# Masking product to GpSimd and weight-transpose evacuation to ScalarE in a fused two-layer kernel

## The chip, the cores and the metric

The kernel runs on the 8 cores of one Trainium2 chip. Each core does the same program on its own 2,048 of the 16,384 token rows, with no exchange between cores. The metric is the device time of the slowest core, in microseconds.

## What is computed

The reference takes x of 4 x 4096 tokens with 4,096 features, and applies two residual layers, each followed by a layer norm without gain or shift:

```python
bm = mask.reshape(Nb, 32, Kb, 32).sum(axis=(1, 3)) > 0      # 32x32 blocks
w  = weight * bm (expanded)                                # block-masked weight
x  = layernorm(x + (x @ w.T + bias))                       # layer 0
# layer 1: dense weight, plus a top-2 router over 8 LoRA experts of rank 16
probs = softmax(x @ Wr.T); w = normalised top-2 of probs
lora  = einsum(x @ A, w, Bm) * 2.0
x  = layernorm(x + (x @ Wb.T + bias + lora))
```

## The kernel before

The 2,048 rows of a core are worked in three chunks of 768, 768 and 512 rows. For each chunk the rows are loaded as bf16 (`xnat`), transposed on TensorE into `x1t`, and passed through layer 0, layer norm and router, layer 1, and the final layer norm with the output.

`layer_pass(L, c, nt, ...)` walks over 16 column groups (`nci`) of 256 output columns. For each group `nci_matmuls` takes the `nt` row tiles (6, 6 and 4) in turn: one matmul of the bias row (L444), 32 matmuls over the contraction (L449), and in layer 1 one more for the LoRA part (L458). They go into one of two PSUM buffers `pmm`, from which DVE adds the result to `xnat` (L469) and takes the layer-norm statistics (L473).

The weights for a group come in two ways. In chunk 0 they are made: for each of two subtiles of 128 weight rows, `gen_subtile` loads 128 x 4096 values as bf16 into `wstg[sl]` by a DMA on the GpSimd queue (L93 is the line of every DMA issue); in layer 0 the subtile is multiplied in place by the block mask in `q2full`, broadcast over 32 columns (L383, on DVE). `gen_transposes` then takes it through TensorE in four batches of eight transposes (L404), each batch into one of two PSUM buffers `pT`, and each batch is copied into `wtb[slw]` (L417, on DVE). `tpool_take` makes TensorE wait until the buffer's last reader is done. Then the group's bias row is loaded into the last row of `wtb` by a DMA on the GpSimd queue, the matmuls start, and SyncE writes the finished `wtb` to `wts` in HBM. In chunks 1 and 2 `wtb` is read back from `wts` and nothing is transposed.

The mask comes from `maskpipe`: a DMA on the GpSimd queue into `mstg`, a reduction over 32 columns on DVE (L326), a small matmul (L338), a comparison (L345), another small matmul (L352) and a copy into `q2full` (L359). Four of these run ahead of layer 0; behind the matmuls of group n of chunk 0 come those for subtiles 2n+4 and 2n+5.

Each engine runs its instructions in the order in which the program writes them, each `@block.<engine>` function behind the one before. Semaphores count: `sT` TensorE, `sV` DVE, `sC` ScalarE; every DMA has one of its own pool. In the GpSimd queue the order for group n of chunk 0 is: load of subtile 2n (waits until the transposes of the subtile two back, which used the same `wstg`, are done), load of subtile 2n+1, bias row, and the two mask loads (each waits for the reduction two back). ScalarE has no work in a layer pass: it does the square root (L616) and the application of the layer norm (L664, or L647 with the output) and the router's exponential (L703).

Of the kernel before, what the change touches and what calls it, by code (L numbers as in the profile page):

```python
# [14 lines left out]
AF = mybir.ActivationFunctionType  # L15
# [24 lines left out]
def build_program(t_core, chunk_sizes):  # L40
# [33 lines left out]
    with contextlib.ExitStack() as st:  # L74
        sem = lambda name: Sem(st, nc, name)
# [6 lines left out]
        sT = sem("sT")  # L82
        sV = sem("sV")
        sC = sem("sC")
        gidx = [0]
        hidx = [0]

# [17 lines left out]
        def sdma(q, dst, src):  # L105
# [49 lines left out]
        pT = [psum("pT0", [128, 1024], BF16), psum("pT1", [128, 1024], BF16)]  # L155
# [6 lines left out]
        block = st.enter_context(nc.Block())  # L162

        state = {
            "pt_free": [0, 0],
            "pt_i": 0,
            "wstg_free": [None, None],
            "mstg_free": [0, 0],
# [18 lines left out]
        def tpool_take(t):  # L187
            k = state["pt_i"] % 2
            state["pt_i"] += 1
            if state["pt_free"][k]:  # L190
                t.wait_ge(sV.h, state["pt_free"][k])
            return k

        gres = [None]
# [27 lines left out]
        tv = sT.n  # L222

        @block.vector
        def _(v, tv=tv):
            v.wait_ge(sT.h, tv)
            sV.inc(v.tensor_copy(wrt[:, :], pT[0][:, 0:KT * E]))
        state["pt_free"][0] = sV.n
        wrt_done = sV.n

        gres = [None]
# [6 lines left out]
        for gp in range(4):  # L238
            @block.tensor
            def _(t, gp=gp, am_s=am_s, am_v=am_v):  # L240
                if gp == 0:
                    t.wait_ge(am_s.h, am_v)
                k = tpool_take(t)
                mm = None
                for j in range(8):
                    kt = gp * 8 + j
                    mm = t.transpose(pT[k][:, j * 128:(j + 1) * 128],
                                     wstg[1][:, kt * 128:(kt + 1) * 128],
                                     ident[:, :])
                sT.inc(mm)  # L250
            tv = sT.n
            kk = (state["pt_i"] - 1) % 2

            @block.vector
            def _(v, gp=gp, tv=tv, kk=kk):
                v.wait_ge(sT.h, tv)
                sV.inc(v.tensor_copy(at[:, gp * 1024:(gp + 1) * 1024],
                                     pT[kk][:, :]))
            state["pt_free"][kk] = sV.n
        at_done = sV.n  # L260

        for e in range(E):
# [10 lines left out]
        for gp in range(4):  # L273
            @block.tensor
            def _(t, gp=gp, bw=bmfb_waits):
                if gp == 0:
                    for s, vv in bw:
                        t.wait_ge(s.h, vv)
                k = tpool_take(t)
                mm = None  # L280
                for j in range(8):
                    ot = gp * 8 + j
                    mm = t.transpose(pT[k][:, j * 128:(j + 1) * 128],
                                     wstg[0][:, ot * 128:(ot + 1) * 128],
                                     ident[:, :])
                sT.inc(mm)
            tv = sT.n
            kk = (state["pt_i"] - 1) % 2

            @block.vector  # L290
            def _(v, gp=gp, tv=tv, kk=kk):
                v.wait_ge(sT.h, tv)
                sV.inc(v.tensor_scalar(bmft[:, gp * 1024:(gp + 1) * 1024],
                                       pT[kk][:, :], 2.0, None, ALU.mult))
            state["pt_free"][kk] = sV.n
        smalls_done_T = sT.n

        state["wstg_free"] = [(sT, smalls_done_T), (sT, smalls_done_T)]
# [66 lines left out]
        def gen_subtile(L, ntt):  # L365
            sl = ntt % 2
            wsrc = w0 if L == 0 else wb
            fw = state["wstg_free"][sl]
            gres = [None]

            @block.gpsimd
            def _(g, ntt=ntt, sl=sl, wsrc=wsrc, fw=fw):
                if fw is not None:
                    g.wait_ge(fw[0].h, fw[1])
                gres[0] = gdma(g, wstg[sl][:, :],
                               wsrc[ntt * 128:(ntt + 1) * 128, :])
            gs, gv = gres[0]
            if L == 0:
                @block.vector
                def _(v, ntt=ntt, sl=sl, gs=gs, gv=gv, q2v=q2_ready[ntt]):  # L380
                    v.wait_ge(gs.h, gv)
                    v.wait_ge(sV.h, q2v)
                    sV.inc(v.tensor_tensor(  # L383
                        wstg[sl][:, :].rearrange("p (kb j) -> p kb j", j=32),
                        wstg[sl][:, :].rearrange("p (kb j) -> p kb j", j=32),
                        q2full[:, ntt * 128:(ntt + 1) * 128]
                        .unsqueeze(2).broadcast_to([128, 128, 32]),
                        ALU.mult))
                return (sV, sV.n)
            return (gs, gv)  # L390

        def gen_transposes(nci, sub, ready):
            sl2 = (nci * 2 + sub) % 2
            slw = nci % 2
            for gp in range(4):
                @block.tensor
                def _(t, gp=gp, sl2=sl2, ready=ready):
                    if gp == 0:
                        t.wait_ge(ready[0].h, ready[1])
                    k = tpool_take(t)  # L400
                    mm = None
                    for j in range(8):
                        kt = gp * 8 + j
                        mm = t.transpose(pT[k][:, j * 128:(j + 1) * 128],  # L404
                                         wstg[sl2][:, kt * 128:(kt + 1) * 128],
                                         ident[:, :])
                    sT.inc(mm)
                tv = sT.n
                kk = (state["pt_i"] - 1) % 2

                @block.vector
                def _(v, gp=gp, sub=sub, tv=tv, kk=kk, slw=slw,
                      scrw=state["wtb_scrw"][slw]):
                    v.wait_ge(sT.h, tv)
                    if scrw is not None:
                        v.wait_ge(scrw[0].h, scrw[1])
                    sV.inc(v.tensor_copy(  # L417
                        wtb[slw][:, :].rearrange("p (kt n) -> p kt n", n=NCW)
                        [:, gp * 8:(gp + 1) * 8, sub * 128:sub * 128 + 128],
                        pT[kk][:, :].rearrange("p (j n) -> p j n", n=128)))  # L420
                state["pt_free"][kk] = sV.n
            state["wstg_free"][sl2] = (sT, sT.n)
            return sV.n

        def nci_matmuls(L, nci, nt, lora, wt_ready, extra_t_waits=(),
                        lora_gate=None):
# [52 lines left out]
        def layer_pass(L, c, nt, lora, lora_gate=None):  # L479
# [3 lines left out]
            for nci in range(NNC):  # L483
                sl = nci % 2
                if c == 0:
# [10 lines left out]
                    def _(g, nci=nci, sl=sl, bsrc=bsrc,  # L496
# [6 lines left out]
                        if wfw is not None:  # L503
# [4 lines left out]
                    bias_rdy = gres[0]  # L508
                    ev_last = subs[-1]
                    nci_matmuls(L, nci, nt, lora, bias_rdy,  # L510
                                extra_t_waits=[(sV, ev_last)],
                                lora_gate=lora_gate)
                    hres = [None]

                    @block.sync
                    def _(sy, L=L, nci=nci, sl=sl, ev=ev_last,
                          br=bias_rdy):
                        sy.wait_ge(sV.h, ev)
                        sy.wait_ge(br[0].h, br[1])
                        hres[0] = hdma(  # L520
                            sy, wts[L, nci, :, :, :].transpose([1, 0, 2]),
                            wtb[sl][:, :].rearrange("p (kt n) -> p kt n",
                                                    n=NCW))
# [28 lines left out]
        def transpose_tile(i, waits):  # L552
            for gp in range(4):
                @block.tensor
                def _(t, i=i, gp=gp, waits=tuple(waits)):
                    if gp == 0:
                        for s, vv in waits:
                            t.wait_ge(s.h, vv)
                    k = tpool_take(t)
                    mm = None  # L560
                    for j in range(8):
                        kt = gp * 8 + j
                        mm = t.transpose(  # L563
                            pT[k][:, j * 128:(j + 1) * 128],
                            xnat[:, i * D + kt * 128:i * D + (kt + 1) * 128],
                            ident[:, :])
                    sT.inc(mm)
                tv = sT.n
                kk = (state["pt_i"] - 1) % 2

                @block.vector
                def _(v, i=i, gp=gp, tv=tv, kk=kk):
                    v.wait_ge(sT.h, tv)
                    sV.inc(v.tensor_copy(  # L574
                        x1t[:, :].rearrange("p (kt t) -> p kt t", t=maxchunk)
                        [:, gp * 8:(gp + 1) * 8, i * 128:(i + 1) * 128],
                        pT[kk][:, :].rearrange("p (j t) -> p j t", t=128)))
                state["pt_free"][kk] = sV.n
            return sV.n

        def input_chunk(c, t0, nt):
# [297 lines left out]
```

## Time and profile before

| | us |
|---|---|
| median of 3 runs | 3383.21 |
| lowest, highest | 3379.64, 3447.7 |
| the profiled execution | 3383.59 |
| its span on the slowest core (core 7) | 3382.1 |
| spans of the 8 cores | 3354.7 to 3382.1 |

The profile is of core 7. Busy time counts the work of an engine, not its waiting. PE is TensorE's matmuls, PEld its weight loads, DVE is VectorE, ACT ScalarE, POOL GpSimd, SP SyncE; a q behind a name is the engine's queue, where it issues DMAs. PEclk or granted clock is the share of 2.4 GHz that TensorE was given; 0.50 is the level of 1.2 GHz. A row of the busy time by stretch has the stretch, its length, then busy time and instructions of PE, PEld, DVE, ACT and POOL, and at the end the granted clock, the busy share of the DMA engines and GB/s. A row of a timeline has start, length, engine, line and instruction, and in brackets how long the engine sat idle before it and what ended that; xN means N instructions in one row.

### The profile page before, as it was taken

What the parts mean: (1) busy time and instruction counts of PE and PEld (TensorE: products, weight loads), DVE (VectorE), ACT (ScalarE), POOL (GpSimd) and SP (SyncE); (2) the same over time, 40 slices, a digit from 0 to 9 for tenths busy, and PEclk for the clock granted to TensorE, in tenths of its full rate; (3) what the DMA queues carried; (4) which work ended last, traced back from release to release, by engine and by line L of the source; (5) the groups of instructions that cost most, each with busy time, mean ns of one, the idle gap of its engine ahead of it and who ended that gap; (6) DMA issues with size and microseconds to landing.
All of it is one profiled execution on the core that took longest, in us unless ns stands there. A gap on an engine that the chain in (4) does not pass through costs nothing.

```text
span 3382.1 us, 49326 instructions; the slowest of 8 cores (3354.7 to 3382.1 us)
## 1 busy us (share of the span) xinstructions
PE 2410.8 (71%) x21109; PEld 1950.0 (58%) x21109; DVE 1069.0 (32%) x1861; ACT 314.5 (9%) x256; POOL 90.7 (3%) x158
## 2 busy tenths in 40 slices
PE   1456565565663588988639999469999289949991
PEld 1345444444543477777528888348888168837881
DVE  1554544545453233233222222222222122232220
ACT  0000000000003100000250000320000520030005
POOL 2000000000000000000000000000000000000000
PEclk9677767676776799999869999679999699969995
DMA  9746464646540265665662333103233645413442
GB/s 103 148 98 128 96 124 93 116 102 115 113 96 7 51 138 124 146 143 121 174 168 78 103 104 82 48 1 104 83 99 98 174 134 146 137 52 96 137 129 99
DMA packets 264257, 364.00 MB, mean 108 GB/s; under 512 B 38626, under 2 KB 173794, under 8 KB 249570
## 3 DMA queue, kind: packets, MB, share of 16 engines
q0 software_dynamic: 50224, 119.63, 21.9%
q1 hardware_dynamic: 204602, 207.66, 21.8%
q10 hardware_dynamic: 9216, 33.56, 2.7%
q8 instruction: 170, 2.79, 0.3%
q14 instruction: 45, 0.37, 0.0%
HBM read 377.69 MB, written 102.76 MB: 142 GB/s over the span
## 4 chain that ended last, share of the span: by engine, by line
PE 68%; DVE 13%; ACT 7%; DMA 5%; issue 4%; DVEq 0%; POOL 0%; ACTq 0%; SPq 0%; POOLq 0%
PE pmm L449 56%; DVE wstg L383 4%; DVE bs2t L326 4%; PE pT L404 4%; PE pmm L444 3%; DVE wtb L417 3%; DMA out<-outstg 2%; PE pT L563 2%; ACT xnat L664 2%; ACT L647 1%; ACT outstg L647 1%; DMA xnat<-xin 1%; ACT L616 1%; PE pH L804 1%; DMA mstg<-mask 1%
## 5 line engine op out<-in xcount | busy, mean ns | idle before, releaser
L449 PE MATMUL pmm<-wtb,x1t 128*128 128x256 bf16 x16384 | 1914.2, 276 | 0.0
L449 PEld LDWEIGHTS pmm<-wtb,x1t 128*128 128x128 bf16 x16384 | 1578.6, 99 | 256.4 <-issue 3.6
L469 DVE SCALAR_TENSOR_TENSOR xnat<-pmm,xnat 128x256 bf16<-128x256 f32 x512 | 217.6, 425 | 1578.6 <-PE pmm L458 790.1
L563 PE MATMUL pT<-ident,xnat 128*128 128x128 bf16 x1024 | 108.2, 285 | 326.6 <-ACT xnat L664 143.3
L404 PE MATMUL pT<-ident,wstg 128*128 128x128 bf16 x2048 | 193.1, 262 | 201.9 <-DVE wstg L383 168.6
L616 ACT ACT_TABLE_LOAD x32 | 41.1, 1283 | 2894.8 <-DVE vpe L609 2887.6
L404 PEld LDWEIGHTS pT<-ident,wstg 128*128 128x128 bf16 x2048 | 161.0, 118 | 232.2 <-issue 223.1
L563 PEld LDWEIGHTS pT<-ident,xnat 128*128 128x128 bf16 x1024 | 91.2, 129 | 343.5 <-issue 341.0
L473 DVE BATCH_NORM_STATS2 bnbt<-xnat 128x6 f32<-128x256 bf16 x512 | 218.7, 427 | 52.8
L417 DVE COPY wtb<-pT 128x1024 bf16<-128x1024 bf16 x256 | 170.8, 688 | 87.7 <-PE pT L404 86.9
L444 PE MATMUL pmm<-wtb,ones 1*128 1x256 bf16 x512 | 143.3, 280 | 42.0 <-DVE wtb L417 39.9
L326 DVE TENSOR_REDUCE bs2t<-mstg 128x128 f32<-128x4096 bf16 x32 | 141.0, 4408 | 3.6 <-DMA mstg<-mask 3.3
L338 PE MATMUL pQ<-bs2t,e4tf 128*4 128x128 f32 x64 | 18.7, 395 | 173.2 <-DVE bs2t L326 173.2
L383 DVE TENSOR_TENSOR wstg<-wstg,q2full 128x4096 bf16<-128x4096 bf16 x32 | 141.3, 4415 | 0.8 <-DMA wstg<-w 0.6
L574 DVE COPY x1t<-pT 128x1024 bf16<-128x1024 bf16 x128 | 87.5, 691 | 145.5 <-PE pT L563 145.4
L444 PEld LDWEIGHTS pmm<-wtb,ones 1*128 1x128 bf16 x512 | 46.5, 91 | 149.2 <-issue 149.2
L338 PEld LDWEIGHTS pQ<-bs2t,e4tf 128*4 128x4 f32 x64 | 3.7, 83 | 179.7 <-issue 179.7
L647 ACT ACT_TABLE_LOAD x64 | 82.1, 1283 | 43.6 <-ACT outstg L647 20.7
L647 ACT ACTIVATE outstg<-xnat,nmb,rstd 128x1024 f32<-128x1024 bf16 x64 | 79.6, 1243 | 0.8
L623 DVE RECIPROCAL rstd<-stdt 128x1 f32<-128x1 f32 x32 | 5.2, 164 | 210.2 <-ACT stdt L616 210.2
L458 PE MATMUL pmm<-bmft,g_t 128*128 128x256 bf16 x256 | 69.8, 273 | 0.0
L664 ACT ACTIVATE xnat<-xnat,nmb,rstd 128x4096 bf16<-128x4096 bf16 x16 | 60.8, 3802 | 0.2
(57 smaller groups left out, 379.7 us busy)
## 6 DMA issues: line engine op xcount, KB each, us to landing
wts<-wtb SPq DMA_DIRECT2D x32, 2112.0 KB, 16.4
mstg<-mask POOLq DMA_DIRECT2D x32, 1024.0 KB, 9.7
wstg<-w POOLq DMA_DIRECT2D x32, 1024.0 KB, 9.3
wstg<-wb POOLq DMA_DIRECT2D x32, 1024.0 KB, 10.0
out<-outstg ACTq DMA_DIRECT2D x64, 512.0 KB, 4.1
xnat<-xin POOLq DMA_DIRECT2D x16, 1024.0 KB, 11.1
wstg<-am POOLq DMA_DIRECT2D x1, 1024.0 KB, 10.9
wstg<-bm POOLq DMA_DIRECT2D x8, 128.0 KB, 11.7
```

The lines of the kernel that those rows point to most:

```text
L326: sV.inc(v.tensor_reduce(bs2t[sl][:, :].unsqueeze(2), mstg[sl][:, :].rearrange("p (kb j) -> p kb j", j=32), AX, ALU.add))
L383: sV.inc(v.tensor_tensor(wstg[sl][:, :].rearrange("p (kb j) -> p kb j", j=32), wstg[sl][:, :].rearrange("p (kb j) -> p kb j", j=32), q2ful ...
L404: mm = t.transpose(pT[k][:, j * 128:(j + 1) * 128], wstg[sl2][:, kt * 128:(kt + 1) * 128], ident[:, :])
L417: sV.inc(v.tensor_copy(wtb[slw][:, :].rearrange("p (kt n) -> p kt n", n=NCW) [:, gp * 8:(gp + 1) * 8, sub * 128:sub * 128 + 128], pT[kk][: ...
L444: t.matmul(pmm[bk][:, 0:NCW], ones1[0:1, :], wtb[sl][0:1, KT * NCW:KT * NCW + NCW], start=True, stop=False)
L449: mm = t.matmul(pmm[bk][:, 0:NCW], x1t[:, kt * maxchunk + i * 128: kt * maxchunk + (i + 1) * 128], wtb[sl][:, kt * NCW:(kt + 1) * NCW], st ...
L469: sV.inc(v.scalar_tensor_tensor(sl_ap, pmm[bk][:, 0:NCW], 1.0, sl_ap, ALU.mult, ALU.add))
L473: sV.inc(v.bn_stats(bnbt[:, i * 96 + nci * 6:i * 96 + (nci + 1) * 6], sl_ap))
L563: mm = t.transpose(pT[k][:, j * 128:(j + 1) * 128], xnat[:, i * D + kt * 128:i * D + (kt + 1) * 128], ident[:, :])
L574: sV.inc(v.tensor_copy(x1t[:, :].rearrange("p (kt t) -> p kt t", t=maxchunk) [:, gp * 8:(gp + 1) * 8, i * 128:(i + 1) * 128], pT[kk][:, :] ...
L647: sC.inc(sc.activation(ob[:, :], xnat[:, i * D + qt * 1024:i * D + (qt + 1) * 1024], AF.Identity, bias=nmb[iset][:, 0:1], scale=rstd[iset] ...
L664: sC.inc(sc.activation(xnat[:, i * D:(i + 1) * D], xnat[:, i * D:(i + 1) * D], AF.Identity, bias=nmb[iset][:, 0:1], scale=rstd[iset][:, 0:1]))
```

## The change

Two operations of chunk 0 move to other engines. The masking product of layer 0 (L383) goes from DVE to GpSimd and counts a new semaphore `sP`; it stands in the GpSimd queue directly behind the load of its own subtile and ahead of the load of the next. The copies of the transposed weights out of `pT` (L417), in both layers, go from DVE to ScalarE, as an activation with the function Identity, and count `sC`. The waits follow: TensorE waits for `sP` before the transposes of a layer-0 subtile and for `sC` before a group's matmuls, SyncE for `sC` before the write to `wts`, and `pt_free` keeps the semaphore with the value, since the two `pT` buffers are now read by DVE (for `x1t`) and by ScalarE (for `wtb`). The operands, shapes and the order of TensorE's and DVE's other work stay.

```diff
         def tpool_take(t):
             k = state["pt_i"] % 2
             state["pt_i"] += 1
-            if state["pt_free"][k]:
-                t.wait_ge(sV.h, state["pt_free"][k])
+            pf = state["pt_free"][k]
+            if pf is not None:
+                t.wait_ge(pf[0].h, pf[1])
             return k
...
             if L == 0:
-                @block.vector
-                def _(v, ntt=ntt, sl=sl, gs=gs, gv=gv, q2v=q2_ready[ntt]):
-                    v.wait_ge(gs.h, gv)
-                    v.wait_ge(sV.h, q2v)
-                    sV.inc(v.tensor_tensor(
+                @block.gpsimd
+                def _(g, ntt=ntt, sl=sl, gs=gs, gv=gv, q2v=q2_ready[ntt]):
+                    g.wait_ge(gs.h, gv)
+                    g.wait_ge(sV.h, q2v)
+                    sP.inc(g.tensor_tensor(
                         wstg[sl][:, :].rearrange("p (kb j) -> p kb j", j=32),
                         wstg[sl][:, :].rearrange("p (kb j) -> p kb j", j=32),
                         q2full[:, ntt * 128:(ntt + 1) * 128]
                         .unsqueeze(2).broadcast_to([128, 128, 32]),
                         ALU.mult))
-                return (sV, sV.n)
+                return (sP, sP.n)
...
-                @block.vector
-                def _(v, gp=gp, sub=sub, tv=tv, kk=kk, slw=slw,
+                @block.scalar
+                def _(sc, gp=gp, sub=sub, tv=tv, kk=kk, slw=slw,
                       scrw=state["wtb_scrw"][slw]):
-                    v.wait_ge(sT.h, tv)
+                    sc.wait_ge(sT.h, tv)
                     if scrw is not None:
-                        v.wait_ge(scrw[0].h, scrw[1])
-                    sV.inc(v.tensor_copy(
+                        sc.wait_ge(scrw[0].h, scrw[1])
+                    sC.inc(sc.activation(
                         wtb[slw][:, :].rearrange("p (kt n) -> p kt n", n=NCW)
                         [:, gp * 8:(gp + 1) * 8, sub * 128:sub * 128 + 128],
-                        pT[kk][:, :].rearrange("p (j n) -> p j n", n=128)))
-                state["pt_free"][kk] = sV.n
+                        pT[kk][:, :].rearrange("p (j n) -> p j n", n=128),
+                        AF.Identity))
+                state["pt_free"][kk] = (sC, sC.n)
             state["wstg_free"][sl2] = (sT, sT.n)
-            return sV.n
+            return sC.n
...
                     nci_matmuls(L, nci, nt, lora, bias_rdy,
-                                extra_t_waits=[(sV, ev_last)],
+                                extra_t_waits=[(sC, ev_last)],
...
-                        sy.wait_ge(sV.h, ev)
+                        sy.wait_ge(sC.h, ev)
```

## Rows read from the trace of the kernel before

**Rows 1.** The page: busy time of each engine; the chain that ended last, by line.

```profile
PE 2410.8 (71%) x21109; PEld 1950.0 (58%) x21109; DVE 1069.0 (32%) x1861; ACT 314.5 (9%) x256; POOL 90.7 (3%) x158
...
PE pmm L449 56%; DVE wstg L383 4%; DVE bs2t L326 4%; PE pT L404 4%; PE pmm L444 3%; DVE wtb L417 3%; DMA out<-outstg 2%; PE pT L563 2%; ACT xnat L664 2%; ACT L647 1%; ACT outstg L647 1%; DMA xnat<-xin 1%; ACT L616 1%; PE pH L804 1%; DMA mstg<-mask 1%
```

**Rows 2.** Busy time by stretch, layers 0 and 1 of chunk 0 and one transpose phase.

```profile
134.00:1003.00 869.00, 512.18 (x4080) 401.47 (x4081) 440.83 (x424) 0.00 (x0) 38.78 (x74) 0.72 0.55 110
...
1154.00:1635.00 481.00, 432.97 (x4090) 355.12 (x4088) 158.63 (x309) 0.00 (x0) 23.63 (x45) 0.99 0.60 134
...
534.45:553.96 19.51, 7.46 (x65) 6.39 (x65) 14.39 (x11) 0.00 (x0) 1.06 (x3) 0.50 0.70 118
```

**Rows 3.** Timeline of layer 0, a group of chunk 0: start us, length us, engine, line.

```profile
534.17 0.26 PE L352 MATMUL pQ<-bm4t,e4b 4*128 4x128 bf16 x1 [0.53 <-DVE bm4t L345]
...
539.41 1.86 PE L404 MATMUL pT<-ident,wstg 128*128 128x128 bf16 x16 [4.98 <-DVE wstg L383]
540.60 0.69 DVE L417 COPY wtb<-pT 128x1024 bf16<-128x1024 bf16 x1 [1.44 <-PE pT L404]
...
552.91 0.69 DVE L417 COPY wtb<-pT 128x1024 bf16<-128x1024 bf16 x1 [0.16 <-PE pT L404]
...
553.96 0.37 PE L444 MATMUL pmm<-wtb,ones 1*128 1x256 bf16 x1 [1.23 <-DVE wtb L417]
...
554.25 5.66 PE L449 MATMUL pmm<-wtb,x1t 128*128 128x256 bf16 x32
...
592.08 0.26 PE L352 MATMUL pQ<-bm4t,e4b 4*128 4x128 bf16 x1 [0.54 <-DVE bm4t L345]
```

**Rows 4.** Timeline of the first group of layer 0, chunk 0.

```profile
134.01 4.43 DVE L383 TENSOR_TENSOR wstg<-wstg,q2full 128x4096 bf16<-128x4096 bf16 x1 [0.58 <-DMA wstg<-w]
...
152.56 0.37 PE L444 MATMUL pmm<-wtb,ones 1*128 1x256 bf16 x1 [1.05 <-DVE wtb L417]
```

**Rows 5.** Timeline of layer 1, two groups of chunk 0.

```profile
1280.28 1.06 PE L404 MATMUL pT<-ident,wstg 128*128 128x128 bf16 x16
...
1286.45 1.29 DVE L417 COPY wtb<-pT 128x1024 bf16<-128x1024 bf16 x2 [0.33 <-PE pT L404]
...
1288.10 0.26 PE L444 MATMUL pmm<-wtb,ones 1*128 1x256 bf16 x1 [1.23 <-DVE wtb L417]
...
1288.30 3.67 PE L449 MATMUL pmm<-wtb,x1t 128*128 128x256 bf16 x32
...
1319.34 5.33 PE L449 MATMUL pmm<-wtb,x1t 128*128 128x256 bf16 x32
```

**Rows 6.** ScalarE by line and form: count, busy us, mean ns, idle before.

```profile
L647 ACT ACT_TABLE_LOAD x64 | 82.1, 1283 | 43.6 <-ACT outstg L647 20.7 <-DVE nmb L625 11.5 <-DMA out<-outstg 11.4
L647 ACT ACTIVATE outstg<-xnat,nmb,rstd 128x1024 f32<-128x1024 bf16 x64 | 79.6, 1243 | 0.8
L664 ACT ACTIVATE xnat<-xnat,nmb,rstd 128x4096 bf16<-128x4096 bf16 x16 | 60.8, 3802 | 0.2
L616 ACT ACT_TABLE_LOAD x32 | 41.1, 1283 | 2894.8 <-DVE vpe L609 2887.6 <-ACT outstg L647 7.2
...
L616 ACT ACTIVATE stdt<-vpe 128x1 f32<-128x1 f32 x32 | 6.5, 204 | 0.4
```

**Rows 7.** Timeline of ScalarE in the output part of chunk 0.

```profile
1666.29 1.28 ACT L647 ACT_TABLE_LOAD   x1 [0.49 <-ACT outstg L647]
1667.59 1.24 ACT L647 ACTIVATE outstg<-xnat,nmb,rstd 128x1024 f32<-128x1024 bf16 x1
1668.91 0.34 ACTq L93 DMA_DIRECT2D out<-outstg  x1
1669.28 1.28 ACT L647 ACT_TABLE_LOAD   x1 [0.45 <-ACT outstg L647]
```

**Rows 8.** DMA issues, 100 to 1000 us: KB each, median us to landing.

```profile
wstg<-w POOLq DMA_DIRECT2D x32, 1024.0 KB, 9.3
...
wtb<-ba POOLq DMA_DIRECT2D x16, 0.5 KB, 9.1
```

More of the change, by code:

```diff
@@ L84, in build_program @@
         sC = sem("sC")
+        sP = sem("sP")
         gidx = [0]
@@ L164, in build_program @@
         state = {
-            "pt_free": [0, 0],
+            "pt_free": [None, None],
             "pt_i": 0,
@@ L227, in _ @@
             sV.inc(v.tensor_copy(wrt[:, :], pT[0][:, 0:KT * E]))
-        state["pt_free"][0] = sV.n
+        state["pt_free"][0] = (sV, sV.n)
         wrt_done = sV.n
@@ L258, in _ @@
                                      pT[kk][:, :]))
-            state["pt_free"][kk] = sV.n
+            state["pt_free"][kk] = (sV, sV.n)
         at_done = sV.n
@@ L294, in _ @@
                                        pT[kk][:, :], 2.0, None, ALU.mult))
-            state["pt_free"][kk] = sV.n
+            state["pt_free"][kk] = (sV, sV.n)
         smalls_done_T = sT.n
@@ L409, in gen_transposes @@
                 kk = (state["pt_i"] - 1) % 2
-                @block.vector
-                def _(v, gp=gp, sub=sub, tv=tv, kk=kk, slw=slw,
+                @block.scalar
+                def _(sc, gp=gp, sub=sub, tv=tv, kk=kk, slw=slw,
                       scrw=state["wtb_scrw"][slw]):
-                    v.wait_ge(sT.h, tv)
+                    sc.wait_ge(sT.h, tv)
                     if scrw is not None:
-                        v.wait_ge(scrw[0].h, scrw[1])
-                    sV.inc(v.tensor_copy(
+                        sc.wait_ge(scrw[0].h, scrw[1])
+                    sC.inc(sc.activation(
                         wtb[slw][:, :].rearrange("p (kt n) -> p kt n", n=NCW)
                         [:, gp * 8:(gp + 1) * 8, sub * 128:sub * 128 + 128],
-                        pT[kk][:, :].rearrange("p (j n) -> p j n", n=128)))
-                state["pt_free"][kk] = sV.n
+                        pT[kk][:, :].rearrange("p (j n) -> p j n", n=128),
+                        AF.Identity))
+                state["pt_free"][kk] = (sC, sC.n)
             state["wstg_free"][sl2] = (sT, sT.n)
-            return sV.n
+            return sC.n
         def nci_matmuls(L, nci, nt, lora, wt_ready, extra_t_waits=(),
@@ L577, in _ @@
                         pT[kk][:, :].rearrange("p (j t) -> p j t", t=128)))
-                state["pt_free"][kk] = sV.n
+                state["pt_free"][kk] = (sV, sV.n)
             return sV.n
```

## The prediction

> **What bounds the kernel now.** I read the page first (busy time, then the chain that ended last), then the busy time of each engine by stage, then the timeline of one column group in each of the two stages that the change touches, and last the ScalarE rows by form, because the change gives ScalarE work that it never had.
>
> TensorE is busy 71% of the span, and the chain that ended last is PE work at L449 for 56%; the two operations that the change moves, `wstg` at L383 and `wtb` at L417, hold 4% and 3% of it [rows 1]. The change touches only chunk 0. There are two stages there: layer 0, 134 to 1003 us, where PE is busy 512 of 869 us at a granted clock of 0.72, and layer 1, 1154 to 1635 us, where it is busy 433 of 481 us at 0.99 [rows 2]. Each has 16 column groups (nci). A group is three things in a row on PE: a transpose phase T (eight batches of eight transposes through two PSUM buffers, each evacuated by L417), a matmul phase M, and in layer 0 the small matmuls of the mask pipeline, which wait for two reductions on DVE.
>
> In layer 0, T runs from the end of the last mask matmul (534.17 + 0.26 = 534.43) to the first matmul of M at 553.96: 19.5 us [rows 3]. PE works little in it: it waits for the product at L383 (4.4 us a time, [rows 4]), then transposes and copies four batches, and again. In layer 1 nothing is multiplied, and T is 1280.28 to 1288.10, 7.8 us [rows 5]. There the last copies (two in 1.29 us) pace PE.
>
> **Removed.** DVE loses 32 products of 4.4 us and 256 copies of 0.69 us. It gives back only what lies in T, and only if the engines that take them are not slower.
>
> **The copies on ScalarE: the step that decides.** In the trace of before ScalarE has 256 instructions [rows 1], and half are not ACTIVATE: L647 has 64 ACTIVATE and 64 ACT_TABLE_LOAD, L616 32 and 32, and the same holds for the 16 of L664 and the 16 of L703 [rows 6]. Even L647, four times the same function behind itself, loads its table each time: load at 1666.29, next load at 1669.28 [rows 7]. Every `@block.scalar` function of this program gets a load of 1.283 us in front of its ACTIVATE, and it starts only after that function's wait. `gen_transposes` opens one such function for each batch. So I expect 256 new loads with the 256 new ACTIVATE.
>
> What one evacuation takes on ScalarE, c: the load 1.283, 0.01 to the ACTIVATE, the ACTIVATE, and the gap to the next load. The ACTIVATE reads 1,024 columns. From L664 (3.802 us for 4,096) and L647 (1.243 for 1,024) the slope is 2.559 / 3,072 = 0.833 ns a column, 0.853 us for 1,024; with the 0.204 of the one-column L616 as the fixed part that is 1.06, while L647 with its two per-partition operands is the upper end, 1.24 [rows 6]. No row shows a PSUM input here; I take 1.06, since the new form has neither operand. The gap: L647's DMA issue begins 0.08 us after the ACTIVATE's end (1668.91 against 1667.59 + 1.24), and the load follows it; I take 0.08. So c = 1.283 + 0.01 + 1.06 + 0.08 = 2.43 us. Lower end 2.34 (no gap), upper end 3.1 (the cadence of L647, 2.99, with a little for waits) [rows 7]. DVE did it in 0.69.
>
> The Trainium skill ("ScalarE activation tables: per-element evaluation and per-set limits", Table sets in the compiler and the runtime) says the loads are placed block by block; the trace agrees, 64 for 64 at L647. Its page "ScalarE: Activation LUTs" (What ACT_TABLE_LOAD costs) says that a switch costs a drain of about 1.38 us besides the 1.283; by it c would be about 3.8, by the row 0.01 us lies between load and ACTIVATE. That is a rival below.
>
> PE fills the other buffer in 1.2 us at most, less than c, so T becomes: first batch, eight evacuations, and the step to M. Layer 0: 1.19 (539.41 to 540.60) + 8 x 2.43 + 0.36 (last copy's end 553.60 to 553.96) = 21.0 us against 19.5, so +1.5 [rows 3]; ScalarE loses all that taking the product off the path gives (2 x 4.4). Over groups 1 to 15: 15 x 1.5 = +22 us. Layer 1: 0.7 for the first batch, for the clock is high, + 19.4 + 0.36 = 20.5 against 7.8: +12.7, times 16 = +203 us. ScalarE was idle here, so nothing else waits for it; PE, in order, does, and M behind it.
>
> **The clock.** In T of layer 0 the granted clock was 0.50, that is 1.2 GHz, with PE busy 7.46 of 19.51 us, and the first 32 matmuls behind it took 5.66 us; in layer 1, after a short T, they took 3.67, and 5.33 in 4 groups of 16, of which one stands in the rows [rows 2, 3, 5]. With T at 20 us in layer 1 I expect the slow first block in all 16: 12 x (5.66 - 3.67) = +24 us. In layer 0 it is paid already.
>
> **The product on GpSimd.** No row shows a POOL product of this size. Lower end: DVE's 4.4 us. What it may take before it counts follows from the queue. POOL now runs, for each subtile, issue, landing (9.3 us), product; the next issue stands behind the product, then come the bias DMA and two mask DMAs, each issue some 0.55 us (POOL's 158 instructions take 90.7 us in all) [rows 1, 8]. The prefetch of the second subtile, of the bias row and of the masks is thus behind the product, where before only DMA issues stood. POOL's own round is 2 x (0.55 + 9.3 + x) + 1.6 = 21.3 + 2x; PE's is T 21.0 + M and masks 38.4 (553.96 to the end of the next group's last mask matmul, 592.08 + 0.26) = 59.4 [rows 3]. So x is hidden behind M and the masks up to 19 us. Between 4.4 and 19 I take the geometric middle, 9.1. The mask DMAs wait, as before, for reductions that end behind M, and have a whole M to land.
>
> The Trainium skill ("GPSIMD Engine Reference", Performance versus the Vector engine) gives 1.96 times the Vector engine's time for a tensor_tensor, which would be 8.7 us, an estimate; no run here shows it, and the sum would be 1 us less.
>
> Only group 0 has no M to hide it. The product starts at 134.0, as now [rows 4]; x, issue and landing 9.9, x again, then T1: 1.19 + 4c + 0.36 = 11.3. M starts at 134.0 + 9.1 + 9.9 + 9.1 + 11.3 = 173.4 against 152.56: +21 us (+11 with 4.4, +41 with 19). The bias row, issued behind the second product, lands after 0.5 + 9.1 = 9.6 us [rows 8], inside those 11.3. If that cover goes (c near 1), it ends last.
>
> **Costed at nothing.** SyncE's writes of `wts` wait for ScalarE's semaphore instead of DVE's and move with M; the next reuse of that `wtb` buffer is a group later. Chunks 1 and 2 have no subtile work. DVE's relief in M is worth nothing: it waits for PE there.
>
> **Sum**, against the profiled execution (3383.6 us, beside a median of 3383.2): 22 + 203 + 24 + 21 = +270, so 3383.6 + 270 = 3654 us, 8% slower.
>
> Ends. c = 2.34 without the clock term and x = 4.4: layer 0 +0.8 x 15 + 11 = 23, layer 1 +12.0 x 16 = 192: 3599. c = 3.1: layer 0 +6.8 x 15 + 24 = 126, layer 1 +18.1 x 16 = 290, clock 24: 3824. I give 3600 to 3800, as 3.1 contains a DMA issue that the new functions lack.
>
> **Rivals.**
> - *No load between equal ACTIVATE* (the other side: faster). Then c = 1.06 + 0.08 = 1.15. Layer 0: T = 1.19 + 9.2 + 0.36 = 10.8, -8.7 x 15 = -131; group 0 +19 (the bias row last); layer 1: 10.3 against 7.8, +2.5 x 16 = +40; the clock at most +10. That is -62, 3322 us, on the edge of 2%. Each 0.1 us of c is 31 x 8 x 0.1 = 25 us, so the change turns to the faster side where c is under 2.43 - 270 / 248 = 1.34. For it: the copies are all Identity, with nothing else between them. Against it: L647 is the same case and loads 64 times [rows 6, 7]. The Trainium skill's rule on table sets in "ScalarE: Activation LUTs" (one load for a run of one set) would give this. Chance 0.07.
> - *The drain besides the load*: c = 3.8, T = 31.9 in layer 0 and 31.5 in layer 1: 12.4 x 15 + 26 + 23.7 x 16 + 24 = +615, 3999 us. Against it: 2.99 us from load to load at L647, DMA issue included, have no room for it. Chance 0.03.
> - *GpSimd becomes the bound*, x over 19 us, over four times DVE's. Each further us costs 2 x 15 = 30 us: at x = 30, 11 x 30 = 330 and 42 in group 0: about 4030 us. For it: no row of POOL arithmetic, and the product broadcasts one operand over 32 columns. Chance 0.05.
> - *DVE and GpSimd contend* for memory: the product then runs beside DVE's 0.42 us adds and 4.4 us reductions. If both reductions became half as long again, that is +4.4 us on each of 14 groups, +62: 3717, inside the range. I give it no chance of its own.
>
> **Chances.** The forecast's mechanism 0.85, the rivals 0.07, 0.03 and 0.05. A change within 2% (68 us) is about what a measurement of this kernel cannot tell from none. The first rival is split between faster and the same: faster 0.03, same 0.05, slower 0.92. Outside 3600 to 3800 are the rivals, 0.15, and a little of my own case.
>
> **What would show it.** Right: ScalarE gains 512 instructions, half of them ACT_TABLE_LOAD at L417's successor; the spacing of the new ACTIVATE in T is near 2.4 us; T in layer 1 is near 20 us and its stage 31.6 to about 45 us a group; the first 32 matmuls behind each T take over 5 us; layer 0 is almost as long as before; PE's waits in T name ScalarE, not POOL. Wrong: fewer loads than ACTIVATE (then faster), PE waiting for POOL in groups 1 to 15 (x over 19), the reductions at L326 longer than 4.4 us, or chunks 1 and 2 of another length.

## Result: 7% slower, and the profile after

The changed kernel takes 3628.4 us in the median against 3381.7 for the kernel before, measured beside it; the ratio is 1.073, with a 95% interval of 1.072 to 1.074. The profiled execution took 3627.8 us (span 3626.2 on core 1), 244 us more than the profiled one of before. The forecast was 3654 us, +270. Some executions of the kernels here ran some per cent longer, with a lower granted clock on the cores of one die (3444.95 us in the first experiment, 0.78 to 0.80 against 0.86 to 0.87); the ratios leave them out. Line numbers of the changed kernel are one to three higher than before: the copy is L419, the product L385, the transposes L406, the bias-row matmul L447.

The page of the changed kernel: the chain that ended last, by engine, and three groups (line, engine, operation, count, busy us, mean ns, idle before it).

```profile
PE 61%; ACT 22%; DVE 6%; DMA 4%; issue 4%; ACTq 1%; POOL 1%; DVEq 0%; SPq 0%; POOLq 0%
...
L419 ACT ACT_TABLE_LOAD x256 | 328.4, 1283 | 1151.6 <-PE pT L406 1147.7
...
L419 ACT ACTIVATE wtb<-pT 128x1024 bf16<-128x1024 bf16 x256 | 262.2, 1024 | 2.9
L385 POOL TENSOR_TENSOR wstg<-wstg,q2full 128x4096 bf16<-128x4096 bf16 x32 | 225.4, 7044 | 351.1 <-DMA wstg<-w 306.7
```

There are 256 table loads for 256 copies, and the loads take longer (1.283 us) than the copies (1.024 us). ScalarE, which carried 7% of the chain that ended last before, now carries 22% of it. The same line of the page of before:

```profile
PE 68%; DVE 13%; ACT 7%; DMA 5%; issue 4%; DVEq 0%; POOL 0%; ACTq 0%; SPq 0%; POOLq 0%
```

Where the 244 us lie is read from the starts of the matmul phase: of groups 0 and 15 in layer 0 and of groups 0 and 15 in layer 1. Timeline of the changed kernel:

```profile
171.59 0.36 PE L447 MATMUL pmm<-wtb,ones 1*128 1x256 bf16 x1 [3.76 <-ACT wtb L419]
...
1030.63 0.37 PE L447 MATMUL pmm<-wtb,ones 1*128 1x256 bf16 x1 [3.87 <-ACT wtb L419]
...
1200.11 0.36 PE L447 MATMUL pmm<-wtb,ones 1*128 1x256 bf16 x1 [3.87 <-ACT wtb L419]
...
1877.94 0.37 PE L447 MATMUL pmm<-wtb,ones 1*128 1x256 bf16 x1 [3.87 <-ACT wtb L419]
```

The same points of the kernel before (group 0 of layer 0, at 152.56, is in [rows 4]), from its timeline:

```profile
1002.60 0.37 PE L444 MATMUL pmm<-wtb,ones 1*128 1x256 bf16 x1 [1.22 <-DVE wtb L417]
...
1161.78 0.26 PE L444 MATMUL pmm<-wtb,ones 1*128 1x256 bf16 x1 [1.22 <-DVE wtb L417]
...
1635.37 0.26 PE L444 MATMUL pmm<-wtb,ones 1*128 1x256 bf16 x1 [1.23 <-DVE wtb L417]
```

| stretch | before, us | after, us | difference |
|---|---|---|---|
| start to M of group 0, layer 0 | 152.6 | 171.6 | +19.0 |
| 15 groups of layer 0 | 850.0 | 859.0 | +9.0 |
| to M of group 0, layer 1 (holds one T of layer 1) | 159.2 | 169.5 | +10.3 |
| 15 groups of layer 1 | 473.6 | 677.8 | +204.2 |
| the rest | 1746.7 | 1748.3 | +1.6 |

The rows sum to 244.1. The chunks without subtile work, in the last row, hardly moved. Some 215 of the 244 us are layer 1 (the fourth row and the T in the third), where DVE had been busy for 153 of 474 us, against 427 of 850 in layer 0. Busy time of the two stretches of 15 groups (stretch, length, busy time of PE, PEld, DVE, ACT, POOL, granted clock, DMA share, GB/s), the kernel before:

```profile
152.56:1002.60 850.04, 504.52 (x4014) 395.02 (x4015) 426.58 (x414) 0.00 (x0) 37.42 (x72) 0.72 0.54 109
1161.78:1635.37 473.59, 427.81 (x4021) 351.04 (x4021) 153.05 (x300) 0.00 (x0) 22.55 (x43) 0.99 0.60 135
```

and the changed kernel:

```profile
171.59:1030.63 859.04, 509.89 (x4015) 394.05 (x4015) 213.72 (x264) 276.87 (x240) 250.05 (x103) 0.71 0.59 109
1200.11:1877.94 677.83, 479.66 (x4021) 383.92 (x4021) 76.64 (x180) 276.86 (x240) 22.11 (x42) 0.79 0.43 93
```

In layer 0 DVE lost half its work (426.6 to 213.7 us) and the stretch became 9 us longer. In layer 1 ScalarE has 277 us of work in 240 instructions (120 copies, 120 loads), and the granted clock fell from 0.99 to 0.79.

One transpose phase of layer 0 in the changed kernel, beside [rows 3]:

```profile
210.68 1.87 PE L406 MATMUL pT<-ident,wstg 128*128 128x128 bf16 x16
...
211.77 1.28 ACT L419 ACT_TABLE_LOAD   x1 [40.43 <-PE pT L406]
213.06 1.02 ACT L419 ACTIVATE wtb<-pT 128x1024 bf16<-128x1024 bf16 x1
214.11 1.28 ACT L419 ACT_TABLE_LOAD   x1
...
230.89 0.36 PE L447 MATMUL pmm<-wtb,ones 1*128 1x256 bf16 x1 [3.96 <-ACT wtb L419]
```

The cadence is 214.11 - 211.77 = 2.34 us with no idle time between, and T is 230.89 - 210.68 = 20.2 us against 19.5 before. One of layer 1, beside [rows 5]:

```profile
1315.39 1.06 PE L406 MATMUL pT<-ident,wstg 128*128 128x128 bf16 x16
...
1335.17 0.37 PE L447 MATMUL pmm<-wtb,ones 1*128 1x256 bf16 x1 [3.87 <-ACT wtb L419]
...
1335.47 6.57 PE L452 MATMUL pmm<-wtb,x1t 128*128 128x256 bf16 x32
```

T is 19.8 us against 7.8 (19.8 in all 16 groups, against 7.7 in the mean of before). The first 32 matmuls behind it take 6.57 us against 3.67; over the 16 groups they take 5.00 to 6.57 us, where before 12 took 3.67 and 4 some 5.3. Who waited for whom from 134 to 1050 us (total, times, longest):

```profile
PE pT L406 <- ACT wtb L419: 132.7, 94, 2.2
...
PE pT L406 <- POOL wstg L385: 17.1, 2, 11.0
```

TensorE waits for GpSimd twice, and both times are in group 0:

```profile
143.01 1.86 PE L406 MATMUL pT<-ident,wstg 128*128 128x128 bf16 x16 [6.13 <-POOL wstg L385]
...
160.93 1.86 PE L406 MATMUL pT<-ident,wstg 128*128 128x128 bf16 x16 [11.01 <-POOL wstg L385]
```

For ScalarE it waits all through.

### The profile page after: what moved, and what is told of

Same layout as the page of the kernel before. It is cut to its first block, busy times and chain, and to the rows that moved or that the text cites. A ratio compares the mean times of both kernels' runs of the same rounds, so it can differ in the third digit from the quotient of the medians.

```text
span 3626.2 us, 49582 instructions; the slowest of 8 cores (3600.6 to 3626.2 us)
## 1 busy us (share of the span) xinstructions
PE 2473.1 (68%) x21109; PEld 1986.2 (55%) x21109; DVE 760.4 (21%) x1573; ACT 904.8 (25%) x768; POOL 316.5 (9%) x190
## 3 DMA queue, kind: packets, MB, share of 16 engines
q1 hardware_dynamic: 204602, 207.66, 20.2%
## 4 chain that ended last, share of the span: by engine, by line
PE 61%; ACT 22%; DVE 6%; DMA 4%; issue 4%; ACTq 1%; POOL 1%; DVEq 0%; SPq 0%; POOLq 0%
PE pmm L452 52%; ACT L419 8%; ACT wtb L419 7%; DVE bs2t L328 4%; PE pmm L447 3%; PE pT L566 2%; ACT xnat L667 2%; ACT L650 2%; ACT outstg L650 2%; DMA xnat<-xin 1%; DMA out<-outstg 1%; ACT L619 1%; PE pH L807 1%; DMA mstg<-mask 1%; PE pmm L461 1%
## 5 line engine op out<-in xcount | busy, mean ns | idle before, releaser
L452 PE MATMUL pmm<-wtb,x1t 128*128 128x256 bf16 x16384 | 1936.5, 278 | 0.0
L406 PE MATMUL pT<-ident,wstg 128*128 128x128 bf16 x2048 | 230.3, 287 | 299.3 <-ACT wtb L419 282.0
L406 PEld LDWEIGHTS pT<-ident,wstg 128*128 128x128 bf16 x2048 | 182.0, 129 | 343.5 <-issue 341.7
L419 ACT ACTIVATE wtb<-pT 128x1024 bf16<-128x1024 bf16 x256 | 262.2, 1024 | 2.9
L385 POOL TENSOR_TENSOR wstg<-wstg,q2full 128x4096 bf16<-128x4096 bf16 x32 | 225.4, 7044 | 351.1 <-DMA wstg<-w 306.7
L447 PE MATMUL pmm<-wtb,ones 1*128 1x256 bf16 x512 | 145.1, 283 | 126.2 <-ACT wtb L419 124.1
L447 PEld LDWEIGHTS pmm<-wtb,ones 1*128 1x128 bf16 x512 | 46.7, 91 | 235.0 <-issue 235.0
L94 POOL DMA_DIRECT2D xnat<-xin x16 | 8.5, 536 | 1142.1 <-ACT outstg L650 1106.3
L94 POOL DMA_DIRECT2D wstg<-wb x32 | 17.3, 540 | 792.8 <-PE pT L406 792.8
## 6 DMA issues: line engine op xcount, KB each, us to landing
mstg<-mask POOLq DMA_DIRECT2D x32, 1024.0 KB, 10.3
wstg<-w POOLq DMA_DIRECT2D x32, 1024.0 KB, 11.5
xnat<-xin POOLq DMA_DIRECT2D x16, 1024.0 KB, 11.1
wstg<-am POOLq DMA_DIRECT2D x1, 1024.0 KB, 11.1
```

The lines of the kernel that those rows point to most:

```text
L385: sP.inc(g.tensor_tensor(wstg[sl][:, :].rearrange("p (kb j) -> p kb j", j=32), wstg[sl][:, :].rearrange("p (kb j) -> p kb j", j=32), q2ful ...
L406: mm = t.transpose(pT[k][:, j * 128:(j + 1) * 128], wstg[sl2][:, kt * 128:(kt + 1) * 128], ident[:, :])
L419: sC.inc(sc.activation(wtb[slw][:, :].rearrange("p (kt n) -> p kt n", n=NCW) [:, gp * 8:(gp + 1) * 8, sub * 128:sub * 128 + 128], pT[kk][: ...
L447: t.matmul(pmm[bk][:, 0:NCW], ones1[0:1, :], wtb[sl][0:1, KT * NCW:KT * NCW + NCW], start=True, stop=False)
L452: mm = t.matmul(pmm[bk][:, 0:NCW], x1t[:, kt * maxchunk + i * 128: kt * maxchunk + (i + 1) * 128], wtb[sl][:, kt * NCW:(kt + 1) * NCW], st ...
```

## The experiments

Theory: the loss is the table load in front of each ScalarE copy, in both layers; the product on GpSimd lies behind the matmuls and is a gain once the copies no longer fill the transpose phase. Rivals: GpSimd's queue, with its late loads, costs; the ACTIVATE itself or the clock costs.

### The product alone on GpSimd

```diff
-                @block.scalar        # copy out of pT
+                @block.vector
-                    sC.inc(sc.activation(..., AF.Identity))
+                    sV.inc(v.tensor_copy(...))
```

> Only the product goes to GpSimd; the copies out of pT stay on DVE at 0.69 us. Theory (the loss is ScalarE's table load in front of each copy, the product on GpSimd is hidden behind the matmuls): the transpose phase of layer 0 shrinks from 19.5 to about 9.2 us (1.19 for the first batch, eight copies paced by PE at about 1.0 us, 0.36), -10.3 x 15 = -154 us; group 0 starts its matmuls some 16 us later, since the bias row lands 9.6 us behind the second product. Layer 1 stays at 31.6 us a group. Total about 3245 us. Rival (GpSimd's late loads and its 7.0 us product are what costs): layer 0 is no shorter than before, PE waits for GpSimd in groups 1 to 15, total 3384 us or more.

Measured: 3210.2 us, ratio to before 0.953 (0.947 to 0.960). Timeline of this run, one T of layer 0 and the first matmuls behind it:

```profile
519.20 1.87 PE L406 MATMUL pT<-ident,wstg 128*128 128x128 bf16 x16
...
527.95 0.26 PE L446 MATMUL pmm<-wtb,ones 1*128 1x256 bf16 x1 [1.23 <-DVE wtb L419]
528.15 3.67 PE L451 MATMUL pmm<-wtb,x1t 128*128 128x256 bf16 x32
```

Its waits from 134 to 850 us (total, times, longest):

```profile
PE pT L406 <- POOL wstg L385: 30.0, 8, 13.8
```

Its busy time in the 15 groups of layer 0, columns as above:

```profile
161.76:835.37 673.61, 468.70 (x4015) 371.22 (x4015) 294.08 (x384) 0.00 (x0) 249.70 (x103) 0.82 0.68 139
```

T fell from 19.5 to 8.8 us here (8.9 in the mean), and 15 groups from 850.0 to 673.6 us: -176 where -154 was expected. T accounts for 159 of the 176. The other 17 are the clock: the first block behind the short T took 3.67 us in 10 of the 15 groups, in the kernel before mostly over 5 (5.66 in [rows 3]), and the stretch had 0.82 instead of 0.72. Group 0 began its matmuls 9.2 us later than before, where 16 was expected: the bias row, issued behind the second product with nothing in front of it in the queue, landed in 1.8 us and not in the 9.6 that I had read from the median. These two misses are most of the 35 us by which the total was below the estimate of 3245. The first rival is out: GpSimd held TensorE for 30.0 us in all, 21.5 of them in the two waits of group 0, and the change is a clear gain. Half of the original change was right.

### The copies alone on ScalarE

```diff
-                @block.gpsimd        # masking product
+                @block.vector
-                    sP.inc(g.tensor_tensor(...))
+                    sV.inc(v.tensor_tensor(...))
```

> Only the copies go to ScalarE; the product stays on DVE at 4.4 us. Theory: layer 1 as in the changed kernel, 45.2 us a group (+214 us); in layer 0 the transpose phase holds one product and eight copies of 2.34 us, 4.7 + 1.19 + 18.7 + 0.36 = 25.0 us against 19.5: +5.5 x 15 + 6 = +88. Total about 3385 + 214 + 88 = 3687 us, above the changed kernel. Rival (GpSimd costs a part of the loss): below 3628 us.

Measured: 3700.7 us in one run. DVE now makes both products of a group back to back (8.75 us), and behind them eight copies pass at 2.34 us each:

```profile
646.65 8.75 DVE L385 TENSOR_TENSOR wstg<-wstg,q2full 128x4096 bf16<-128x4096 bf16 x2
...
671.50 0.37 PE L447 MATMUL pmm<-wtb,ones 1*128 1x256 bf16 x1 [3.87 <-ACT wtb L419]
```

That is 24.9 us from the products' start, 25.2 from the end of the last mask matmul; 25.0 were expected. In layer 1 the spacing of the groups was the changed kernel's, 44.6 to 46.2 us. So without GpSimd's part the kernel is slower still, by 73 us, 14 more than expected.

### Both moves in layer 0, the copies of layer 1 on DVE

```diff
+                if L == 0:
                     @block.scalar
                     ...activation(..., AF.Identity)
+                else:
+                    @block.vector
+                    ...tensor_copy(...)
```

> The changed kernel, with layer 1's copies back on DVE; layer 0 has both moves. Theory: layer 1 returns to 31.6 us a group and to the high clock, -214 us: about 3414 us, 30 us over before. Rival (the loss is spread over both layers or comes from the shared chain of chunk 0): clearly above 3440 us.

Measured: 3400.6 us in one run, 13 below the estimate. Layer 1 returned to 31.0 to 32.7 us a group and to first blocks of mostly 3.67 us. 3627.8 - 3400.6 is 227 us. By position 217 of them lie from the last group of layer 0 to the last of layer 1 and belong to layer 1's copies (the table above has 214.5 against the kernel before). The other 10 lie mostly ahead of them, where both kernels are the same: group 0 began its matmuls at 164.6 instead of 171.6 us, because its first product began 4.6 us earlier and its load landed sooner. One execution beside another differs by that much there.

### Four copies in one ScalarE function

```diff
-            for gp in range(4): ... @block.scalar: wait, activation
+            for gp in range(4): ...            # TensorE's batches only
+            @block.scalar
+            def _(sc, ...):
+                for gp, tv, kk in evs:
+                    sc.wait_ge(sT.h, tv)
+                    sC.inc(sc.activation(..., AF.Identity))
```

> The changed kernel, with the four copies of a subtile in one ScalarE function instead of four. Theory: 64 table loads in the place of 256, so a subtile costs 1.28 + 4 x 1.1 us. Transpose phase in layer 0: 1.19 + 11.4 + 0.36 = 12.9 us against 19.5 (-6.6 x 15 + 16 = -83 us), in layer 1: 0.7 + 11.4 + 0.36 = 12.5 against 7.8 (+75 us, and up to 25 for the clock). Total 3375 to 3400 us. Rival (the ACTIVATE itself or the low clock after a long phase is the loss, the load overlaps something): over 3550 us. Second rival (a load comes in front of each ACTIVATE whatever the function): 256 loads and 3628 us.

Measured: 3397.4 us, ratio 1.006 (1.004 to 1.007). The copies by form:

```profile
L425 ACT ACTIVATE wtb<-pT 128x1024 bf16<-128x1024 bf16 x256 | 248.6, 1021 | 15.9 <-PE pT L408 14.9
L425 ACT ACT_TABLE_LOAD x64 | 82.1, 1283 | 1164.8 <-PE pT L408 1164.4
```

Timeline of one T in layer 0:

```profile
563.63 1.94 ACT L425 ACTIVATE wtb<-pT 128x1024 bf16<-128x1024 bf16 x2
...
565.91 1.94 ACT L425 ACTIVATE wtb<-pT 128x1024 bf16<-128x1024 bf16 x2 [0.34 <-PE pT L408]
...
568.22 1.28 ACT L425 ACT_TABLE_LOAD   x1 [0.38 <-PE pT L408]
```

The total is in the expected range, 3375 to 3400. The work is the same: as many copies, in the same order, at 1.02 us each. Only 192 loads are gone, and with them 231 us. The first blocks behind T did not get faster (5.6 to 6.4 us in layer 1), so none of the 231 us is the clock. This settles the cause: the load, not the ACTIVATE, and it is placed once per ScalarE function. The waits for TensorE stood between the four copies as before, so a wait does not bring a load. Without a load two copies take 2.28 us (565.91 - 563.63), so 1.14 us each, and TensorE's batches are again part of the pace.

### Eight copies in one ScalarE function

> The changed kernel with the eight copies of a group in one ScalarE function: 32 table loads in front of the copies instead of 256 (64 with four in a function, 3397 us). Theory: one load less on the path of each of 31 groups than with four, 31 x 1.28 = 40 us: about 3357 us. Rival (with four in a function the load of the second subtile was hidden behind TensorE's batch): 3390 us or more.

The edit is the one above, with the function behind both subtiles of a group. Measured: 3339.1 us in one run, 1.1% under before (3376.8 beside it) and 58 us under the one with four. It loads 32 times for these copies. The estimate was 3357. In layer 0 the spacing fell from 51.2 to 47.8 us in most groups, more than a load; in layer 1 only from a mean of 37.6 to 37.5. Timeline of the first block of 32 matmuls behind a T, in layer 0 and in layer 1:

```profile
590.71 3.67 PE L443 MATMUL pmm<-wtb,x1t 128*128 128x256 bf16 x32
...
1326.68 6.59 PE L443 MATMUL pmm<-wtb,x1t 128*128 128x256 bf16 x32
```

Busy time of that T and of what follows it, layer 1 first, then layer 0:

```profile
1315.27:1326.38 11.11, 6.62 (x66) 5.24 (x64) 0.85 (x2) 9.17 (x9) 1.33 (x3) 0.67 0.40 66
1326.38:1352.75 26.37, 26.37 (x204) 20.84 (x205) 4.26 (x10) 0.00 (x0) 0.25 (x1) 0.88 0.58 135
579.00:590.51 11.51, 7.50 (x65) 6.22 (x65) 0.29 (x1) 9.04 (x9) 0.53 (x1) 0.58 0.89 150
590.51:613.50 22.99, 22.91 (x198) 18.80 (x198) 4.26 (x10) 0.00 (x0) 10.76 (x3) 1.00 0.67 158
```

The two T are as long (11.1 and 11.5 us), but behind the one in layer 0 the matmuls had the full clock at once (1.00, 3.67 us), and behind the one in layer 1 they began at the lower level (6.59 us, 0.88 in the mean). The same time, split where the granted clock changes:

```profile
568.20:588.60 20.40, 8.86 (x68) 6.53 (x69) 8.31 (x6) 7.48 (x8) 5.33 (x5) 0.50 0.69 121
588.62:590.51 1.89, 0.27 (x4) 0.13 (x3) 0.00 (x0) 1.54 (x2) 0.00 (x0) 1.00 1.11 160
1315.27:1319.05 3.78, 1.67 (x26) 1.34 (x23) 0.85 (x2) 3.07 (x3) 0.00 (x0) 1.00 0.00 0
1319.07:1326.38 7.31, 4.95 (x40) 3.90 (x41) 0.00 (x0) 6.07 (x7) 1.33 (x3) 0.50 0.61 101
1326.38:1332.70 6.32, 6.32 (x30) 4.24 (x31) 0.00 (x0) 0.00 (x0) 0.25 (x1) 0.50 0.99 162
```

In layer 0 the clock had fallen to 0.50 before T began at 579.0, among the mask work, and was back at 1.00 before T ended. In layer 1 it was 1.00 when T began, fell inside it, and stayed at 0.50 for the first 6.3 us of the matmuls. So the load saved in layer 1 (T shorter by 0.8 us in the mean) was given back to the clock (first block longer by 0.7), and in layer 0 the clock gave extra: T shorter by 1.5 us, and the first blocks of groups 0 to 14 shorter by 21 us in all.

### The product twice and three times

```diff
+                    for rep_ in range(2):        # 3 in the second run
+                        if rep_:
+                            g.wait_ge(sP.h, sP.n)
                         sP.inc(g.tensor_tensor(... ALU.mult))
```

> The changed kernel with the product on GpSimd done twice (the mask is 0 or 1, so the values are the same), x = 14.1 us instead of 7.0. Theory (GpSimd's own round, two landings, two products and four issues, is hidden behind the matmuls as long as 21.3 + 2x stays under the group's 58.1 us): groups 0 to 13 keep their 58.1 us spacing; group 0 starts 14 us later and the group without masks (44.1 us) grows by about 5. Total about 3647 us. Rival (each product is on the path): 2 x 7.1 x 15 more, about 3850 us.

> The same with the product done three times, x = 21.1 us. Theory: above the bound of about 18 us, GpSimd's round becomes the spacing: 2 x (0.6 + 9.3 to 10.5 + 21.1) + 1.6 = 64 to 66 us instead of 58.1, +6 to +8 in 14 groups, some 20 in the group without masks and 28 in group 0. Total 3755 to 3790 us, and PE waits for GpSimd in every group. Rival (additive from the start): 2 x 14.1 x 16 more, about 4080 us. Second rival (hidden anyway): 3656 us.

Measured: twice, 3649.1 us in the profiled execution, ratio 1.080 (1.078 to 1.082); three times, 3895.7 us in one run. With two products group 0's matmuls began 9.7 us later, but its product had begun 4.3 us earlier, which makes 14.0; that is as expected. The 15 groups took 869.8 us on this core instead of 859.0, where +5 was expected; in the profile the other seven cores took 857.7 to 860.0, against 856.3 to 859.0 in the changed kernel. The additive rival (3850 us) is out: a product of 14 us is still all but hidden.

With three products TensorE waited for GpSimd in every group, but the spacing of groups 0 to 13 became 71.0 to 72.5 us where I had expected 64 to 66, and the total missed the expected 3755 to 3790 us by over 100. (Some 45 us of it are not the product's: they lie behind layer 1, 1793.5 us against 1748.3, where the kernels are the same, and only on two of the eight cores; two others lost 27 to 29 us in layer 1 instead.) GpSimd's timeline names what the spacing lacked:

```profile
719.64 0.60 POOL L94 DMA_DIRECT2D wstg<-w  x1
...
728.43 21.43 POOL L388 TENSOR_TENSOR wstg<-wstg,q2full 128x4096 bf16<-128x4096 bf16 x3 [8.19 <-DMA wstg<-w]
...
750.34 1.09 POOL L94 DMA_DIRECT2D mstg<-mask  x2
...
751.41 0.56 POOL L94 DMA_DIRECT2D wstg<-w  x1
...
769.72 21.44 POOL L388 TENSOR_TENSOR wstg<-wstg,q2full 128x4096 bf16<-128x4096 bf16 x3 [17.75 <-DMA wstg<-w]
```

The load of the first subtile, issued behind two masks of the same size, is waited for 17.75 us; that of the second subtile, 8.19 us. GpSimd's round is thus 19.9 (749.86 to 769.72) + 8.8 + 2x, and 28.7 + 42.9 = 71.6 is the spacing measured. From these waits I estimate the bound on x in the changed kernel, where a group is 58.1 us: (58.1 - 28.7) / 2 = 14.7 us, not 19. The run with x = 14.1 us, hidden on seven of eight cores, fits it; no run stands between 14.1 and 21.4.

### Loads first

```diff
-  GpSimd: load 2n, product 2n, load 2n+1, product 2n+1, bias row, masks
+  GpSimd: load 2n, load 2n+1, bias row, product 2n, product 2n+1, masks
```

> The product on GpSimd and the copies on DVE, as in the run with the product only (3210 us), but in the GpSimd queue both subtile loads and the bias row stand ahead of the two products. Theory: PE waited for GpSimd 8 times, 30.0 us in all, 13.8 of them in group 0, because the second load stands behind the first product; most of that goes, and the bias row no longer lands last. 20 to 30 us less: about 3185 us. Rival (the late loads are hidden): 3210 us.

Measured: 3187.2 us, ratio 0.943 (0.942 to 0.945), 23 us under the product-only run. The expectation was 20 to 30 us less. Group 0 began at 154.9 instead of 161.8 us, and the 15 groups took 661.4 instead of 673.6; TensorE waited for GpSimd for 10.6 us, twice, instead of 30.0.

### The mask pipeline inside the matmul phase

```diff
-                        for ntt in (nci * 2 + 4, nci * 2 + 5):
-                            maskpipe(ntt)            # behind all row tiles
+                # behind row tiles 0, 2, 3 and 2, 4, 5: reduction,
+                # first small matmul and comparison, second and copy
```

> The run with the loads first (3187 us), and the mask pipeline of a group spread over its row tiles: the reductions on DVE behind tiles 0 and 2, the small matmuls on TensorE behind tiles 2 to 5, instead of all behind the matmuls. Theory (with the product gone from DVE, the two reductions and their small matmuls, 12.7 us behind the last tile, are what is left on the path besides transposes and matmuls): the spacing in layer 0 falls from 44.7 us to that of GpSimd's round, 18 for the load behind the masks, 9 for the next, a product or two not covered and the issues, about 35 us. -9.5 x 14 = -133: about 3054 us, 3030 to 3090. Rival (the DMA engines, busy 71% at 45 us a group, or GpSimd's loads take over at once): 3150 us or more.

Measured: 3063.6 us, ratio 0.904 (0.898 to 0.909); 3054 was expected. The starts of two groups' matmuls:

```profile
485.11 0.37 PE L459 MATMUL pmm<-wtb,ones 1*128 1x256 bf16 x1 [1.22 <-DVE wtb L431]
...
519.70 0.27 PE L459 MATMUL pmm<-wtb,ones 1*128 1x256 bf16 x1 [1.23 <-DVE wtb L431]
```

34.6 us for this group, against 57.8 in the kernel before (553.96 to the next group's start at 611.78); over the 15 groups the mean is 35.8. The chain that ended last now has 5% for the loads of `wstg` and 5% for the product, so GpSimd's round is in the pace. This is the fastest version here: the product on GpSimd behind its loads, the copies on DVE, the masks between the row tiles.

## Why the prediction was right, point by point

- **A load with every copy.** Right, 256 of 256, and shown as the cause by taking 192 and 224 of them away with the copies and their order unchanged. The Trainium skill's sentence on loads placed block by block ("ScalarE activation tables: per-element evaluation and per-set limits", Table sets in the compiler and the runtime) agrees with all three counts, 256, 64 and 32.
- **c = 2.43 us.** Measured 2.34, which was my lower end. The gap to the next load is 0.03 us and not 0.08 where no DMA issue stands between (1.02 us from 213.06, next load at 214.11), and the ACTIVATE took 1.024 and not 1.06 us. That is 0.09 x 8 x 31 = 22 of the 26 us by which the sum was high. The Trainium skill ("ScalarE: Activation LUTs", What ACT_TABLE_LOAD costs) adds a drain of 1.38 us for every switch to a different set. Here one function follows itself, and a drain has no room in 2.34 us, of which 1.28 and 1.02 are the two instructions; that rival is out. No run here shows what a change of set costs.
- **Layer 0.** +1.5 us a group predicted, +0.6 measured (9.0 / 15), by the same term. That the product's time saved is eaten by the copies holds: with the copies on DVE the 15 groups lose 176 us.
- **Layer 1.** 203 + 24 predicted, 214.5 measured: T is 19.8 us instead of 20.5. By the timeline, T grew by 12.0 us a group, 192 us; the rest is the matmul phase, 25.4 us a group (45.2 - 19.8) against 23.8, and that is the slow first block.
- **The clock.** Right in layer 1, mechanism and size: a long T is followed by a slow first block in every group, and the 16 first blocks took 25 us more than before, against the 24 predicted. What I left out is the other direction: with a short T the first block is often fast, which the product-only run gained on top in layer 0.
- **GpSimd's product.** x was 7.04 us (I took 9.1 from bounds), 1.6 times DVE's 4.41. The Trainium skill's factor of 1.96 ("GPSIMD Engine Reference", Performance versus the Vector engine) would give 8.7, an estimate; its figure is of another type and size, and the measured one counts. The product was hidden in groups 1 to 15. The step that failed is the bound of 19 us: I used the median landing of 9.3 us for both loads. With GpSimd as the pace the one behind the masks is waited for 17.8 us, and the bound is about 14.7. At 7 us it made no difference.
- **Group 0.** +21 predicted, +19.0 measured, and the closeness is partly luck. The forecast has two products of 9.1 us, 4.1 us too much. Measured are in their place a first product that started at 135.7 instead of 134.0, 1.7 us, and a second load that was waited for longer. From the first product's start to the matmuls it is 35.9 us against 18.6, +17.3.
- **Rivals.** The other side (no load between equal ACTIVATE, 3322 us) is about what the kernel with eight copies in a function does, 3339 us, by another way of writing it. GpSimd as the bound did not come: it would take a product twice as long as the 7.04 us measured. Contention did not either, by the times in the last section.

## What to carry to other kernels

Before work is given to an idle engine, count what each instruction of it brings with it in the trace of that engine: here half of ScalarE's instructions were table loads, and writing the same eight copies in one function instead of eight was worth 289 us. An operation on a slower engine is free only within the slack of that engine's own round, and the round holds every wait in its queue, so take a load's landing by its place behind other transfers and not by the median. When a move of two operations loses, measure them apart: one was worth -5%, the other +9.5%. The two do not simply add: the product's move is worth 168 us with the copies on DVE and 73 us with them on ScalarE, where the copies fill the time that it frees.

## What the runs showed of the hardware that I had not expected

- Two transposing phases of the same length (11.1 and 11.5 us), with TensorE busy 6.62 and 7.50 us in them, were followed by matmuls at 0.88 and at 1.00 of the clock. In the one followed by the full clock, the clock had already been at 0.50 when the phase began. What decides it is open; no run here separates it from what stood before the phase (matmuls up to its start in layer 1; 13 us of little work in layer 0).
- GpSimd's product beside DVE's work slowed neither: it took 7.04 to 7.05 us every time, and DVE's reduction 4.40 to 4.42 us, as before. In the changed kernel one of the 32 reductions ran beside a product, in the product-only run 15 did, at the same times.
- A 1 MB load behind two others in the same queue was waited for 17.75 us, one with no other load in flight 8.2. The queue alone is not shown as the cause: in the changed kernel the second load has no other in front of it and is waited for 13.5 us; it was issued at 757.2, 3 us behind SyncE's write of `wts`, which may be what slows it, but no run leaves that write out.

```profile
771.29 7.04 POOL L385 TENSOR_TENSOR wstg<-wstg,q2full 128x4096 bf16<-128x4096 bf16 x1 [13.48 <-DMA wstg<-w]
```
